# Two PSUM banks in one exponential: a softmax step on ScalarE, its bias operand and its semaphores

## The chip, the core and the metric

One core of one Trainium2 chip. The metric is the device time of one execution in microseconds (us). The engines are PE (TensorE: matmuls and transposes, with PEld for its weight loads), ACT (ScalarE), DVE (VectorE), POOL (GpSimd) and SP (SyncE, which issues DMAs). Work passes from one to the next through semaphores.

## The reference

Two token sequences of 2048, width 256, are normalised. To each token are added the output of an attention with 16 heads of 16 columns and relative positions, and that of a mixture of experts. The attention is what matters here:

```
scores = einsum('bhld,bhrd->bhlr', Q, K) * scale + einsum('bhld,lrd->bhlr', Q, rel_k)
attn = softmax(scores, axis=-1)
out = einsum('bhlr,bhrd->bhld', attn, V) + einsum('bhlr,lrd->bhld', attn, rel_v)
```

The inputs are fp32. The kernel holds the exponentials as a sum of two fp16 parts, a high and a low one, so that PE can multiply them in fp16.

## The kernel before, in words

`project` makes the planes of Q, K and V, `attend` does the attention, `mix` the experts. Only `attend` is changed. It works on 32 heads (2 sequences of 16) with 16 query blocks of 128 rows each: 512 units u; the block within its head is c = u % 16. Every engine walks through the same steps k, and in step k each does its part of a different unit, by the lags `LAG_S, LAG_A, LAG_X, LAG_PV = 3, 4, 5, 6`. The order inside a step is written out by hand in each engine's `step`; an engine does its work strictly in that order.

A unit has 2048 keys, which are four groups of 512, taken in `GROUP_ORDER = (0, 2, 1, 3)`; e counts them in that order. Pair 0 is e = 0 and 1, pair 1 is e = 2 and 3. The path of a unit:

- PE, `score_banks` (L918): raw scores into four rotating PSUM banks. DVE, `search_bank` (L1146 with the relative part, L1150 without) and `maximum` (L1160, L1162): the largest score of each row.
- ACT, `maximum_low` (L1091); PE, `max_rows` (L932, L933): the maximum is put in a row beside the queries; ACT, `query_rows` (L1101): that goes to SBUF as q_max.
- PE, `turned_scores` (L952, L960), twice per unit, once for each pair: the scores once more, keys on the partitions, less the maximum. L952 transposes the relative part, 0 to 5 tiles of a pair by the block; L960 adds the products. e even goes into one PSUM bank, e odd into another, so each pair uses the same two banks.
- ACT, `exponentials` (L1077): one for each e, PSUM to the fp32 buffer `pt_full[e]`.
- The high part: DVE for e = 0, 1 (L1170), ACT for e = 2, 3 (L1085). The low part is the difference: POOL for e = 0, 1, 2 (L850), DVE for e = 3 (L1178). A group that is partly near the diagonal and partly far takes two instructions.
- PE, `values` (L984): probabilities times V. PE, `rel_values` (L1011): the relative values of the half head before, an eighth in each step; in the first step of a half, where c is 0 or 8, all its four quarters come at the end of the step, else two come between the pairs. Then `pick_values` (L1026) once in a half head.
- For later units ACT also copies the relative products out of PSUM (`rel_evac`, L1069), two copies per step. POOL prepares a head's V parts (L835 to L839), two per step while c is 2 to 5 in the turning, and adds up the output of a half head.

The order in a step, shortened to what counts here. PE: turned pair 0, scores, relative products, two quarters of relative values, values e = 0, 1; turned pair 1, scores, `max_rows`, values e = 2, 3, two quarters of relative values. ACT: exponentials 0 and 1, `maximum_low`, two copies, exponentials 2 and 3, `query_rows`, high parts 2 and 3. DVE: search two banks, low part e = 3 of the unit before, high parts 0 and 1, search two banks, `maximum`. POOL: low parts 0, 1, 2, then its other work.

The waits that the change touches. A turned bank e may be written when the exponential two places before, on the same bank, is done (L947 to L949). The exponential of e waits for its own bank to be turned, and for the low part of the same e in the unit before, which reads the same `pt_full[e]` (L1073 to L1076, `wait_low` at L728). The high parts wait for their e's exponential (L1082, L1167).

Of the kernel before, what the change touches and what calls it, by code (L numbers as in the profile page):

```python
# [547 lines left out]
def attend(nc, hbm, keep):  # L548

    with ExitStack() as ctx:  # L550
# [20 lines left out]
        ident_scaled = sb("ident_scaled", [P, P], BF16)  # L571
        q_max = [sb(f"q_max{i}", [P, P], FP16) for i in range(2)]
        ident_half = sb("ident_half", [P, P], FP16)
        exp_bias = sb("exp_bias", [P, 1])
        pt_full = [sb(f"pt_full{i}", [P, CH]) for i in range(E)]
        pt_near = [sb(f"pt_near{i}", [P, 2, HALF_C, REL_BLOCKS, P], FP16) for i in range(2)]
        pt_far = sb("pt_far", [P, 2, CH], FP16)
        rel_out = sb("rel_out", [P, HALF_C, SHIFT_GROUPS, SHIFTS])
# [3 lines left out]
        inv_sum = [sb(f"inv_sum{i}", [P, HALF_C, 1]) for i in range(2)]  # L582
        o_sum = [sb(f"o_sum{i}", [P, HALF_C, DK]) for i in range(2)]
        out = [sb(f"out{i}", [P, HALF_C, DK]) for i in range(2)]
        psum = [ctx.enter_context(nc.psum_tensor(f"pb{i}", [P, CH], FP32)) for i in range(8)]
        score_ps, x_ps, r_ps = psum[:BANKS], psum[BANKS:BANKS + 2], psum[7]
        o_ps = psum[6][:, 0:HALF_C * VW]

        s_qin = [sem(f"b_queries{i}") for i in range(2)]
        s_kin = [sem(f"b_keys{i}") for i in range(2)]  # L590
# [301 lines left out]
        def _(pe):  # L892
# [43 lines left out]
            def turned_scores(it, u, pair):  # L936

                c, b = u % NB, (u // NB) % 2
                if pair == 0:

                    pe.wait_ge(s_q, it * STEP + u + 1)
                steps = (2 * pair, 2 * pair + 1)
                near = {}
                for e in steps:
                    g = GROUP_ORDER[e]
                    near[e] = [blk for blk in range(4 * g, 4 * g + 4) if kind_of(c, blk) == MID]
                    if 4 * u + e >= 2 and (near[e] or e % 2):  # L947

                        pe.wait_ge(s_exp, it * (4 * STEP) + 4 * u + e - 1)  # L949
                    for blk in near[e]:  # L950
                        col = (blk - c - window(c)[0]) * P
                        nc.tensor.matmul(x_ps[e % 2][:, (blk - 4 * g) * P:(blk - 4 * g + 1) * P],  # L952
                                         skewed[u % 4][:, col:col + P], keep["ident"][:, :], is_transpose=True,
                                         start=(blk == near[e][0]), stop=False)
                for i in range(4):
                    for e in steps:
                        g = GROUP_ORDER[e]
                        tile, blk = g // 2, 4 * g + i
                        col = (blk - tile * NB // 2) * P
                        ins = nc.tensor.matmul(x_ps[e % 2][:, i * P:(i + 1) * P],  # L960
                                               k_stack[b][tile_rows(tile, STACK + 2), kind_of(c, blk), col:col + P],
                                               q_max[u % 2][tile_rows(tile, STACK + 2), :],
                                               start=(i == 0 and not near[e]), stop=(i == 3))
                        if i == 3:
                            ins.then_inc(s_x[e % 2], 1)
# [94 lines left out]
        @block.scalar  # L1060
        def _(act):
            def rel_evac(it, k, n):

                act.wait_ge(s_g, it * (2 * STEP) + 2 * k + n + 1)
                if n == 0 and k >= 2:

                    act.wait_ge(s_gw[k % 2], stored(it, k - 2))
                half = RELN // 2
                nc.scalar.copy(rel[k % 2][:, n * half:(n + 1) * half], bank_of("rel", k, n)[:, 0:half]).then_inc(s_ge, 1)  # L1069

            def exponentials(it, u, e):

                act.wait_ge(s_x[e % 2], it * (2 * STEP) + 2 * u + e // 2 + 1)  # L1073
                if u >= 1:

                    wait_low(act, it, u - 1, e)  # L1076
                nc.scalar.activation(pt_full[e][:, :], x_ps[e % 2][:, :], ACT.Exp, bias=exp_bias[:, 0:1]).then_inc(s_exp, 1)  # L1077

            def high_part(it, u, e):

                c, g = u % NB, GROUP_ORDER[e]
                act.wait_ge(s_exp, it * (4 * STEP) + 4 * u + e + 1)  # L1082
                wait_pt_free(act, it, u, e)
                for a, z, near in pieces(c, g):
                    ins = nc.scalar.copy(pt_piece(c, 0, a, z, near), pt_full[e][:, (a - 4 * g) * P:(z - 4 * g) * P])  # L1085
                ins.then_inc(s_ha, 1)

            def maximum_low(it, u):

                act.wait_ge(s_rm, it * (2 * STEP) + 2 * u + 2)  # L1090
                nc.scalar.activation(max_columns(u, 1), max_columns(u, 0), ACT.Identity,  # L1091
                                     bias=neg_max[:, u % 2:u % 2 + 1], scale=-1.0).then_inc(s_nm, 1)

            def query_rows(it, u):

                act.wait_ge(s_mt, it * STEP + u + 1)
                if u >= 2:

                    for s in s_x:
                        act.wait_ge(s, it * (2 * STEP) + 2 * (u - 1))  # L1100
                nc.scalar.copy(q_max[u % 2][:, :], bank_of("max", u, 0)[:, 0:P]).then_inc(s_q, 1)  # L1101

            act.wait_ge(s_const, 5)

            def step(it, k):
                turning = exists(it, k - LAG_X)
                if turning:
                    exponentials(it, k - LAG_X, 0)
                    exponentials(it, k - LAG_X, 1)
                if exists(it, k - LAG_A):  # L1110
                    maximum_low(it, k - LAG_A)
                if exists(it, k):
                    for n in range(2):
                        rel_evac(it, k, n)
                if turning:
                    exponentials(it, k - LAG_X, 2)
                    exponentials(it, k - LAG_X, 3)
                if exists(it, k - LAG_A):
                    query_rows(it, k - LAG_A)
                if turning:  # L1120
                    high_part(it, k - LAG_X, 2)
                    high_part(it, k - LAG_X, 3)

            pipeline(act, step)

        @block.vector
        def _(dve):
# [36 lines left out]
            def high_part(it, u, e):  # L1164

                c, g = u % NB, GROUP_ORDER[e]
                dve.wait_ge(s_exp, it * (4 * STEP) + 4 * u + e + 1)  # L1167
                wait_pt_free(dve, it, u, e)
                for a, z, near in pieces(c, g):
                    ins = nc.vector.tensor_copy(pt_piece(c, 0, a, z, near), pt_full[e][:, (a - 4 * g) * P:(z - 4 * g) * P])  # L1170
                ins.then_inc(s_hd, 1)
# [43 lines left out]
            nc.vector.memset(q_stack[1][:, :], 0.0).then_inc(s_pre, 1)  # L1215
            nc.vector.tensor_copy(ident_half[:, :], keep["ident"][:, :]).then_inc(s_const, 1)
            nc.vector.tensor_scalar(ident_scaled[:, :], keep["ident"][:, :], 1.0 / MAX_SCALE, None, ALU.mult).then_inc(s_const, 1)
            nc.vector.memset(exp_bias[:, :], PROB_SCALE_LN).then_inc(s_const, 1)
            for parts in max_parts:
                nc.vector.memset(parts[:, :], 0.0).then_inc(s_const, 1)  # L1220
            dve.wait_ge(s_const, 5)

            def step(it, k):
                a, t = k - LAG_S, k - LAG_X
# [673 lines left out]
```

## Time and profile before

| | |
|---|---|
| three runs | 3463.78, 3464.99, 3466.43 us; median 3464.99 |
| profiled execution | span 3463.7 us from the first to the last instruction; no other time is listed for it |
| mean granted TensorE clock | 0.953; 1.00 in the attention stage |
| PE busy | 3194.2 us, 92% |
| DVE busy | 2813.3 us, 81% |
| ACT busy | 2634.6 us, 76%; exponentials (L1077) 1313.5 us in 2048 instructions |
| POOL busy | 2262.5 us, 65%; low parts (L850) 1857.7 us in 1984 |

How to read it: the attention stage runs from about 185 us to about 2890 us, in heads of about 84 us. Busy times are shares of the whole span, and an average over stages with different limits. Matmuls are pipelined and their ends are modelled: each is shown for some 0.2 us, and the next may start long before that end. In a row of the timeline the two first numbers are the start and the time to the end of the last instruction of the row, both in us; xN says how many instructions of the same kind follow each other in it; what stands in square brackets is idle time before it and who ended it.

### The profile page before, as it was taken

What the parts mean: (1) busy time and instruction counts of PE and PEld (TensorE: products, weight loads), DVE (VectorE), ACT (ScalarE), POOL (GpSimd) and SP (SyncE); (2) the same over time, 40 slices, a digit from 0 to 9 for tenths busy, and PEclk for the clock granted to TensorE, in tenths of its full rate; (3) what the DMA queues carried; (4) which work ended last, traced back from release to release, by engine and by line L of the source; (5) the groups of instructions that cost most, each with busy time, mean ns of one, the idle gap of its engine ahead of it and who ended that gap; (6) DMA issues with size and microseconds to landing.
All of it is one profiled execution on the core that took longest, in us unless ns stands there. A gap on an engine that the chain in (4) does not pass through costs nothing. (4 is left out here: it accounts for less than half of the span.)

```text
span 3463.7 us, 165894 instructions
## 1 busy us (share of the span) xinstructions
PE 3194.2 (92%) x64918; PEld 2524.8 (73%) x64918; DVE 2813.3 (81%) x7853; ACT 2634.6 (76%) x5852; POOL 2262.5 (65%) x2526
## 2 busy tenths in 40 slices
PE   7589999999999999999999999999999996999990
PEld 4357777777777777777777777777777785579980
DVE  6479999999999999999999999999999986534443
ACT  3288888888888888888888888888888893234440
POOL 0167777777777777777777777777777774700006
PEclk9779999999999999999999999999999997589995
DMA  7776666666666666666666666666666664712224
GB/s 212 228 230 216 221 220 221 221 221 224 218 221 224 221 223 224 222 218 224 221 223 224 223 217 221 224 224 221 224 218 222 222 217 161 239 51 69 62 62 145
DMA packets 356374, 701.28 MB, mean 202 GB/s; under 512 B 59545, under 2 KB 168706, under 8 KB 355346
## 3 DMA queue, kind: packets, MB, share of 16 engines
q1 hardware_dynamic: 349458, 673.92, 60.3%
q0 software_dynamic: 6144, 16.79, 1.5%
q8 instruction: 518, 8.49, 1.1%
q14 instruction: 254, 2.08, 0.2%
HBM read 343.02 MB, written 347.46 MB: 199 GB/s over the span
## 5 line engine op out<-in xcount | busy, mean ns | idle before, releaser
L850 POOL TENSOR_TENSOR pt_near<-pt_full,pt_near 128x512 f16<-128x512 f32 (+3 forms) x1984 | 1857.7, 965 | 583.8 <-DVE pt_near L1170 583.8
L1077 ACT ACTIVATE pt_full<-pb,exp_bias 128x512 f32<-128x512 f32 x2048 | 1313.5, 688 | 305.7 <-PE pb L960 183.9
L1011 PEld LDWEIGHTS pb<-pt_near,table_high 128*128 128x128 f16 x18432 | 794.6, 97 | 145.1 <-issue 106.4
L1011 PE MATMUL pb<-pt_near,table_high 128*128 128x64 f16 (+6 forms) x18432 | 884.8, 187 | 15.7 <-DVE rel_out L1203 14.6
L1150 DVE TENSOR_REDUCE part_max<-pb 128x1 f32<-128x512 f32 (+3 forms) x1376 | 771.2, 574 | 131.0 <-PE pb L918 130.0
L1011 PE MATMUL pb<-pt_near,table_low 128*128 128x64 f16 (+6 forms) x9216 | 851.4, 187 | 0.0
L1011 PEld LDWEIGHTS pb<-pt_near,table_low 128*128 128x128 f16 x9216 | 772.7, 97 | 0.0
L1146 DVE CUSTOM_DVE_ANT_0 near_sum<-pb,skewed 128x512 bf16<-128x512 f32 (+3 forms) x1216 | 675.6, 571 | 109.4 <-PE pb L918 85.0
L952 PE MATMUL pb<-ident,skewed 128*128 128x128 f32 x3840 | 621.6, 285 | 20.5 <-ACT q_max L1101 19.2
L1170 DVE CAST pt_near<-pt_full 128x512 f16<-128x512 f32 (+3 forms) x1280 | 532.3, 466 | 0.3 <-PE pb L984 0.3
L984 PE MATMUL pb<-v_head,pt_near 128*128 128x33 f16 x13440 | 507.2, 178 | 9.1 <-POOL pt_near L850 5.5
L984 PEld LDWEIGHTS pb<-v_head,pt_near 128*128 128x128 f16 x13440 | 431.6, 96 | 48.3 <-POOL pt_near L850 31.0
L1069 ACT COPY rel<-pb 128x384 f32<-128x384 f32 x1024 | 437.6, 486 | 37.2 <-PE pb L901 32.4
L952 PEld LDWEIGHTS pb<-ident,skewed 128*128 128x128 f32 x3840 | 409.0, 141 | 49.0 <-ACT q_max L1101 32.2
L1085 ACT CAST pt_near<-pt_full 128x512 f16<-128x512 f32 (+3 forms) x896 | 426.5, 527 | 0.0
L918 PE MATMUL pb<-k_stack,q_stack 48*128 48x512 f16 (+3 forms) x2592 | 402.0, 336 | 24.3 <-DVE part_max L1146 18.0
L960 PE MATMUL pb<-q_max,k_stack 50*128 50x128 f16 x8192 | 409.8, 220 | 15.6 <-ACT pt_full L1077 13.6
L960 PEld LDWEIGHTS pb<-q_max,k_stack 50*128 50x128 f16 x8192 | 232.5, 95 | 183.9 <-issue 137.9
L1479 POOL DMA_INDIRECT stage<-y_slots_scratch,slot x64 | 60.6, 947 | 366.4 <-DMA y_slots_scratch<-y_group 347.2
L1178 DVE TENSOR_TENSOR pt_far<-pt_full,pt_far 128x512 f16<-128x512 f32 (+3 forms) x416 | 293.8, 706 | 0.0
L1085 ACT CAST pt_far<-pt_full 128x512 f16<-128x512 f32 (+3 forms) x416 | 247.0, 594 | 0.0
L901 PE MATMUL pb<-rk_stack,q_stack 48*128 48x384 f16 x1024 | 179.9, 326 | 39.2 <-DMA q_stack<-planes_scratch 30.5
(182 smaller groups left out, 4063.3 us busy)
## 6 DMA issues: line engine op xcount, KB each, us to landing
skewed<-rel_scratch SPq DMA_DIRECT2D x256, 576.0 KB, 5.3
rel_scratch<-rel SPq DMA_DIRECT2D x416, 319.5 KB, 3.4
rel_scratch<-rel SPq DMA_DIRECT2D x320, 320.0 KB, 2.8
skewed<-rel_scratch SPq DMA_DIRECT2D x64, 512.0 KB, 4.6
skewed<-rel_scratch SPq DMA_DIRECT2D x64, 448.0 KB, 4.3
k_stack<-planes_scratch SPq DMA_DIRECT2D x192, 96.0 KB, 4.7
planes_scratch<-planes SPq DMA_DIRECT2D x64, 256.0 KB, 2.3
rel_scratch<-rel SPq DMA_DIRECT2D x64, 256.0 KB, 2.7
```

The lines of the kernel that those rows point to most:

```text
L850: ins = nc.gpsimd.tensor_tensor(pt_piece(c, 1, a, z, near), pt_full[e][:, (a - 4 * g) * P:(z - 4 * g) * P], pt_piece(c, 0, a, z, near), AL ...
L918: ins = nc.tensor.matmul(ps[:, a - bank * CH:z - bank * CH], q_stack[b][tile_rows(tile), c * P:(c + 1) * P], k_stack[b][tile_rows(tile), k ...
L952: nc.tensor.matmul(x_ps[e % 2][:, (blk - 4 * g) * P:(blk - 4 * g + 1) * P], skewed[u % 4][:, col:col + P], keep["ident"][:, :], is_transpo ...
L960: ins = nc.tensor.matmul(x_ps[e % 2][:, i * P:(i + 1) * P], k_stack[b][tile_rows(tile, STACK + 2), kind_of(c, blk), col:col + P], q_max[u ...
L984: ins = nc.tensor.matmul(o_ps[:, i * VW:(i + 1) * VW], src[:, cols], rhs, start=(blk == 0 and part == 0), stop=(blk == NB - 1 and part == 1))
L1011: ins = nc.tensor.matmul(acc[:, c0:c1, :], keep[table][:, w:w + P], pt_near[half][:, part, c0:c1, d - M_LO, a * SHIFTS:(a + 1) * SHIFTS], ...
L1069: nc.scalar.copy(rel[k % 2][:, n * half:(n + 1) * half], bank_of("rel", k, n)[:, 0:half]).then_inc(s_ge, 1)
L1077: nc.scalar.activation(pt_full[e][:, :], x_ps[e % 2][:, :], ACT.Exp, bias=exp_bias[:, 0:1]).then_inc(s_exp, 1)
L1085: ins = nc.scalar.copy(pt_piece(c, 0, a, z, near), pt_full[e][:, (a - 4 * g) * P:(z - 4 * g) * P])
L1146: ins = nc.vector.tensor_tensor_reduce(out=near_sum[:, col:col + z - a], in0=src, in1=skewed[k % 4][:, col:col + z - a], scale=1.0, scalar ...
L1150: ins = nc.vector.tensor_reduce(best, src, axis=AX.X, op=ALU.max)
L1170: ins = nc.vector.tensor_copy(pt_piece(c, 0, a, z, near), pt_full[e][:, (a - 4 * g) * P:(z - 4 * g) * P])
```

## The change

The two turned banks become one PSUM tensor of two banks, `x_pair`, and the four `pt_full` buffers become two of twice the size. One ACT instruction takes the exponentials of both banks of a pair. It waits for both banks to be turned, and for the low parts of both e in the unit before. The constant in the exponent, 12 ln 2, was a column in SBUF and is now an immediate. `s_exp` counts pairs: PE waits once, at the start of a pair, for the whole pair before; the high parts wait for their pair.

```
-        exp_bias = sb("exp_bias", [P, 1])
-        pt_full = [sb(f"pt_full{i}", [P, CH]) for i in range(E)]
+        pt_pair = [sb(f"pt_full{i}", [P, 2, CH]) for i in range(E // 2)]
+        pt_full = [pt_pair[e // 2][:, e % 2, :] for e in range(E)]
...
-        psum = [ctx.enter_context(nc.psum_tensor(f"pb{i}", [P, CH], FP32)) for i in range(8)]
-        score_ps, x_ps, r_ps = psum[:BANKS], psum[BANKS:BANKS + 2], psum[7]
-        o_ps = psum[6][:, 0:HALF_C * VW]
+        score_ps = [ctx.enter_context(nc.psum_tensor(f"pb{i}", [P, CH], FP32)) for i in range(BANKS)]
+        x_pair = ctx.enter_context(nc.psum_tensor("px", [P, 2, CH], FP32))
+        x_ps = [x_pair[:, i, :] for i in range(2)]
+        o_ps = ctx.enter_context(nc.psum_tensor("po", [P, CH], FP32))[:, 0:HALF_C * VW]
+        r_ps = ctx.enter_context(nc.psum_tensor("pr", [P, CH], FP32))
...
-                    if 4 * u + e >= 2 and (near[e] or e % 2):
-                        pe.wait_ge(s_exp, it * (4 * STEP) + 4 * u + e - 1)
+                    if 2 * u + pair >= 1 and e % 2 == 0:
+                        pe.wait_ge(s_exp, 2 * u + pair)
...
-            def exponentials(it, u, e):
-                act.wait_ge(s_x[e % 2], it * (2 * STEP) + 2 * u + e // 2 + 1)
-                if u >= 1:
-                    wait_low(act, it, u - 1, e)
-                nc.scalar.activation(pt_full[e][:, :], x_ps[e % 2][:, :], ACT.Exp, bias=exp_bias[:, 0:1]).then_inc(s_exp, 1)
+            def exponentials(it, u, pair):
+                for i in range(2):
+                    act.wait_ge(s_x[i], 2 * u + pair + 1)
+                    if u >= 1:
+                        wait_low(act, it, u - 1, 2 * pair + i)
+                nc.scalar.activation(pt_pair[pair][:, :, :], x_pair[:, :, :], ACT.Exp, bias=PROB_SCALE_LN).then_inc(s_exp, 1)
...
-                act.wait_ge(s_exp, it * (4 * STEP) + 4 * u + e + 1)
+                act.wait_ge(s_exp, 2 * u + e // 2 + 1)
...
                 if turning:
                     exponentials(it, k - LAG_X, 0)
-                    exponentials(it, k - LAG_X, 1)
...
                 if turning:
-                    exponentials(it, k - LAG_X, 2)
-                    exponentials(it, k - LAG_X, 3)
+                    exponentials(it, k - LAG_X, 1)
...
-                dve.wait_ge(s_exp, it * (4 * STEP) + 4 * u + e + 1)
+                dve.wait_ge(s_exp, 2 * u + e // 2 + 1)
...
-            nc.vector.memset(exp_bias[:, :], PROB_SCALE_LN).then_inc(s_const, 1)
```

The waits for the set-up's constants (`s_const`) count four instead of five.

## Rows read from the trace of the kernel before

**Rows 1.** Span, and busy time by engine, clock and DMA from 400 to 2800 us.

```profile
core 0 of [0], span 3463.7 us
...
core 0: us, PE busy (x) PEld busy (x) DVE busy (x) ACT busy (x) POOL busy (x), PEclk, DMA share, GB/s
400.00:2800.00 2400.00, 2326.59 (x54457) 1852.12 (x54453) 2185.51 (x6323) 2128.52 (x4815) 1866.45 (x2104) 1.00 0.68 221
```

**Rows 2.** List of waits: who waited for whom, us in total, times, longest.

```profile
ACT pt_full L1077 <- PE pb L960: 183.9, 333, 1.5
ACT pt_full L1077 <- POOL pt_near L850: 103.6, 197, 1.0
PE pb L952 <- ACT q_max L1101: 19.2, 95, 0.9
```

**Rows 3.** Timeline of PE and ACT, end of block 9 of a head.

```profile
1502.70 0.20 PE L1011 MATMUL pb<-pt_near,table_high 128*128 128x16 f16 x2
1502.75 0.17 PE L1011 MATMUL pb<-pt_near,table_low 128*128 128x16 f16 x1
1502.89 0.33 PE L952 MATMUL pb<-ident,skewed 128*128 128x128 f32 x1
...
1502.57 0.27 ACT L1101 CAST q_max<-pb 128x128 f16<-128x128 f32 x1
```

**Rows 4.** Groups of ACT by shape: busy us, mean ns, idle before.

```profile
L1077 ACT ACTIVATE pt_full<-pb,exp_bias 128x512 f32<-128x512 f32 x2048 | 1313.5, 688 | 305.7 <-PE pb L960 183.9 <-POOL pt_near L850 103.6 <-DVE pt_far L1178 0.3
...
L1085 ACT CAST pt_near<-pt_full 128x512 f16<-128x512 f32 x416 | 260.8, 645 | 0.0
...
L1085 ACT CAST pt_near<-pt_full 128x128 f16<-128x128 f32 x160 | 50.8, 317 | 0.0
...
L1536 ACT COPY y_group<-pc 128x512 f32<-128x512 f32 x39 | 22.8, 585 | 3.1 <-PE pc L1802 3.1
```

**Rows 5.** Block 8: timeline of ACT, POOL and PE, and busy times in its rest.

```profile
1493.04 1.27 ACT L1077 ACTIVATE pt_full<-pb,exp_bias 128x512 f32<-128x512 f32 x2
...
1492.01 1.30 POOL L850 TENSOR_TENSOR pt_near<-pt_full,pt_near 128x256 f16<-128x256 f32 x2
...
1493.78 0.66 PE L952 MATMUL pb<-ident,skewed 128*128 128x128 f32 x4
...
1494.37:1497.91 3.54, 3.54 (x93) 3.26 (x92) 3.46 (x15) 3.23 (x8) 2.16 (x4) 1.00 0.85 309
...
1496.26 0.30 ACT L1101 CAST q_max<-pb 128x128 f16<-128x128 f32 x1
```

**Rows 6.** Block 4: timeline of POOL, ACT and DVE.

```profile
1469.11 2.27 POOL L850 TENSOR_TENSOR pt_near<-pt_full,pt_near 128x512 f16<-128x512 f32 x2
...
1471.47 0.69 ACT L1077 ACTIVATE pt_full<-pb,exp_bias 128x512 f32<-128x512 f32 x1 [0.43 <-POOL pt_near L850]
...
1471.92 0.90 DVE L1170 CAST pt_near<-pt_full 128x512 f16<-128x512 f32 x1
...
1476.26 0.29 DVE L1150 TENSOR_REDUCE part_max<-pb 128x1 f32<-128x128 f32 x1 [1.15 <-PE pb L918]
```

**Rows 7.** Block 2: timeline of DVE and ACT around pair 1.

```profile
1461.61 0.68 DVE L1178 TENSOR_TENSOR pt_far<-pt_full,pt_far 128x512 f16<-128x512 f32 x1
...
1462.17 1.26 ACT L1077 ACTIVATE pt_full<-pb,exp_bias 128x512 f32<-128x512 f32 x2
```

**Rows 8.** Block 8 of the last head but one: POOL and PE.

```profile
2756.09 1.30 POOL L850 TENSOR_TENSOR pt_near<-pt_full,pt_near 128x256 f16<-128x256 f32 x2
...
2757.86 0.44 PE L952 MATMUL pb<-ident,skewed 128*128 128x128 f32 x2
```

**Rows 9.** Block 0: POOL's low part of the block before, PE's pair 1.

```profile
1532.80 1.30 POOL L850 TENSOR_TENSOR pt_near<-pt_full,pt_near 128x128 f16<-128x128 f32 x2
...
1534.94 0.40 PE L960 MATMUL pb<-q_max,k_stack 50*128 50x128 f16 x8 [0.42 <-ACT pt_full L1077]
```

**Rows 10.** Block 15: POOL's low parts of block 14, PE's pair 1.

```profile
1526.88 2.33 POOL L850 TENSOR_TENSOR pt_near<-pt_full,pt_near 128x512 f16<-128x512 f32 x2 [1.44 <-DVE pt_near L1170]
...
1530.24 0.31 PE L952 MATMUL pb<-ident,skewed 128*128 128x128 f32 x1
```

More of the change, by code:

```diff
@@ L1101, in query_rows @@
                 nc.scalar.copy(q_max[u % 2][:, :], bank_of("max", u, 0)[:, 0:P]).then_inc(s_q, 1)
-            act.wait_ge(s_const, 5)
+            act.wait_ge(s_const, 4)
             def step(it, k):
@@ L1217, in _ @@
             nc.vector.tensor_scalar(ident_scaled[:, :], keep["ident"][:, :], 1.0 / MAX_SCALE, None, ALU.mult).then_inc(s_const, 1)
-            nc.vector.memset(exp_bias[:, :], PROB_SCALE_LN).then_inc(s_const, 1)
             for parts in max_parts:
                 nc.vector.memset(parts[:, :], 0.0).then_inc(s_const, 1)
-            dve.wait_ge(s_const, 5)
+            dve.wait_ge(s_const, 4)
             def step(it, k):
```

## The prediction

> **What bounds the kernel now.** I read the shares of a long stretch first, then the list of waits, then single instructions. The span is 3463.7 us; the 2400 us between 400 and 2800, attention at its steady pace, hold PE busy for 97%, DVE 91%, ACT 89%, POOL 78%, at a granted clock of 1.00 [rows 1]. From that alone one would say that PE is the bound and that a shorter ACT buys nothing. The list of waits seems to agree: PE waits for q_max for 19.2 us in all [rows 2]. But a matmul is shown busy until its modelled end, so a short stall hides behind the one before it; starts must be compared. At the end of query block 9 PE starts its last L1011 matmuls 0.03 apart, the last at 1502.75, and then the next block's first transpose only at 1502.89; ACT's copy of q_max ends at 1502.84 [rows 3]. So 0.14 - 0.03 = 0.11 us there is a wait for ACT. The two engines run a ring: PE turns pair 1 of a block, ACT takes its two exponentials and then copies q_max, and only then may PE begin the next block. A shorter ACT pays on that ring, but only until PE's own work closes the gap.
>
> The second thing to see is what the exponentials wait for: PE (183.9 us), and POOL's subtraction (103.6 us in 197 waits [rows 2]), since an exponential may overwrite its buffer only when the low part of the block before has been taken from it. Which bank that wait is for decides this change.
>
> **The change part by part.** *Length of one joint exponential.* One of 512 columns takes 688 ns; casts of 512 and 128 columns take 645 and 317, so a column costs 0.854 ns; a copy of 512 columns out of PSUM, with no bias operand, takes 585 [rows 4]. 1024 columns are then 585 + 437 = 1.02 us if the operand's cost goes, 688 + 437 = 1.13 if it stays; less than the bare copy is excluded, as every column still passes. I take 1.03, nearest to the copy, which like the new instruction reads PSUM without the operand. A pair takes 1.27 today [rows 5]. Saved: 0.24 us on each of 1024 pairs, 246 us of ACT's time, of which only what lies on the ring counts.
>
> *Hand-over times.* An exponential starts 0.09 after the POOL instruction it waits for (end 1471.38, start 1471.47 [rows 6]); PE starts 0.05 after the ACT instruction it waits for (1502.84, 1502.89 [rows 3]).
>
> *The gain.* q_max can come 0.24 earlier, so the stall of 0.11 goes in each of the seven blocks 9 to 15, which look alike: 0.77 us per head at most. In blocks 1 to 3 nothing is won, because the joint pair 1 must also wait for DVE's low part of the fourth bank. In block 2 that ends at 1462.29, so the pair would run from 1462.38 to 1463.41; today it ends at 1463.43 [rows 7]. Blocks 4 to 6 are paced by POOL, which there also prepares the next head's values: ACT sits idle 0.43 for it inside pair 0 [rows 6]. The joint pair 0 would end there at 1471.47 + 1.03 = 1472.50 against 1472.16. PE turns pair 1 later for it, but POOL's queue, which sets the pace, does not wait for that: nothing won, nothing charged.
>
> *The cost.* PE needed only the first exponential of a pair to start turning the next pair; now it needs both, and the joint one cannot start before POOL's low parts of both banks are done. Block 8: the first exponential starts at 1493.04 and, at 0.69, ends at 1493.73; PE turns pair 1 from 1493.78. POOL's second low part ends at 1492.01 + 1.30 = 1493.31 [rows 5]. New: 1493.31 + 0.09 + 1.03 + 0.05 = 1494.48, so PE is 0.70 late, and all it has left in the step stands behind that wait: the scores DVE searches next, the maximum's rows, the values, the relative values. I looked for slack that could absorb it. From 1494.37 to the next block at 1497.91 PE has none (3.54 of 3.54 busy); q_max was ready at 1496.56, 1.35 before its use [rows 5]; and all relative values stand at the end of this step, so nothing is there to do while PE waits. What is queued behind the joint wait on ACT (the maximum's low part, two copies) moves by 1494.43 - 1494.31 = 0.12, covered by PE's own 0.70. The same rows stand in the last head but one: 2757.39 + 1.17 = 2758.56 against 2757.86 [rows 8], again 0.70. I charge 0.70 for each of the 32 heads.
>
> Block 0 has the same wait: POOL ends at 1534.10, PE would start at 1535.27 against 1534.94 [rows 9], 0.33 late.
>
> *What eats the gain.* POOL's low parts of a block follow PE's scores of that block through DVE, so a lead that PE wins reaches POOL one block later, and the pair wait takes some of it back. In block 15 POOL ends at 1529.21, PE would start at 1530.38 against 1530.24 [rows 10]: 0.14 late without any lead, more with one. The blocks between lie alike with less; I put 0.20 on them, an estimate. Per head the gain that stays is 0.77 - 0.14 - 0.33 - 0.20 = 0.10.
>
> *The small edits, together.* DVE's high part of a first bank waits for 1.03 instead of 0.69. The tightest place is block 4, where DVE comes at 1471.92 and would be held until 1472.55; it idles 1.15 later in that step [rows 6], which covers this. The dropped constant, its memset and a semaphore count lie in the set-up, once: nothing. The PSUM tensors are only named and placed anew: nothing.
>
> *Sum.* 32 x (0.70 - 0.10) = 19 us. The profiled execution has a span of 3463.7, which would become 3483. The median of the three runs, 3464.99, stands 1.3 above that span, so 3484.
>
> **A rule against the change.** In block 8 PE starts on the first bank 0.05 after that bank's exponential ended, while the second still runs [rows 5]. The Trainium skill, PSUM — Partial Sum Buffer, section "PSUM bank collisions raise a hardware error", asks to guard PSUM with semaphores by bank and quadrant; by that rule a bank may be handed back as soon as its own reader is done, as before, and one guard for two banks gives that away. By the rule the sum holds the 0.70 in block 8; were a pair guard free, it would hold the gain alone.
>
> **The rivals.** *Faster.* One mechanism: the pair wait in block 8 falls away because POOL's second low part of block 7 comes at least 0.70 earlier relative to PE. Then the seven stalls are won whole: 32 x 0.77 = 25 us, 3440; with half of that kept, 3452. For it: that low part stands behind DVE, and where the two engines' work is interleaved otherwise it could move. Against: both take their work in a fixed order, and nothing ahead of it in that stretch becomes shorter. It decides when the price of block 8 falls below what blocks 9 to 15 win. The Trainium skill, Advanced Engine Details and Errata, section "The Read-Write Bubble", says that the bubble between instructions is exposed, and advises large tiles and reading several PSUM banks in one instruction; by that rule alone this case is the likely one, and the trace agrees with it on the 0.24 saved per pair, not on who waits.
>
> *No change.* The lead is not eaten: 0.77 won against 0.70 paid, 32 x 0.07 = 2 us, 3463. For it: the stalls are plain in rows 3. Against: rows 9 and 10.
>
> *Slower still.* The immediate saves nothing and the joint instruction takes 1.13. Then block 8 costs 0.80, blocks 0 and 15 cost 0.10 more each, and of the wait for DVE in blocks 1 to 3 (0.08 each by rows 7) some 0.10 stays: 0.80 - 0.10 + 0.20 + 0.10 = 1.0 per head, 32 us, 3497.
>
> *Not what it says.* Two banks in one instruction run as two passes, 1.27 per pair: nothing is won (-0.77 becomes 0), and blocks 8, 0 and 15 pay 0.94, 0.57 and 0.38, about 1.9 per head, 61 us, 3526. Against: the 0.854 ns per column of rows 4 leave no second start.
>
> **How the numbers follow.** Forecast 0.60, its own range 3474 to 3493 (a net gain kept of 0.4 to a loss of 0.2); faster 0.15; no change 0.13; slower still 0.10; two passes 0.02. The range takes in all but the last and most of the faster case: 3455 to 3498. About 0.2% (7 us) is what a measurement can tell from no change. Slower by over 0.2%: 0.60 + 0.10 + 0.02 = 0.72; within 0.2%: 0.13; faster: 0.15.
>
> **What would show it.** Exponentials of 128x1024 at 1.02 to 1.05 us, 1024 of them, and ACT's busy time down by some 240 us; ACT's idle time for POOL above 103.6, and some for DVE, where there was none to speak of; in block 8 of each head PE idle before pair 1, near 0.5 shown, and pair 1 starting 1.1 after the joint exponential began; the first transposes of the blocks after 9 right behind the L1011 before them. I am wrong if block 8 shows no such gap, if PE makes it up before the next head, or if blocks 9 to 15 keep a growing lead.

## The result, and the profile after

The changed kernel takes 3478.55 us, the median of 6 runs (3476.7 to 3478.8), against 3465.61 for 6 runs of the kernel before beside them: ratio 1.0037, interval 1.0025 to 1.0048. It is slower by 13 us, where 19 were forecast; 3478.55 lies in the range. The profiled execution has a span of 3477.0 us, 13.3 more than before.

The profile page's totals by engine (busy us, share of the span, instructions), and the busy times of the stretch from 400 to 2800 us (columns as in [rows 1]):

```profile
PE 3168.1 (91%) x64918; PEld 2523.3 (73%) x64918; DVE 2821.4 (81%) x7852; ACT 2403.9 (69%) x4828; POOL 2252.0 (65%) x2526
```

```profile
400.00:2800.00 2400.00, 2292.84 (x54226) 1843.00 (x54226) 2185.58 (x6297) 1912.93 (x3884) 1847.63 (x2095) 1.00 0.68 220
```

ACT has lost 231 us of work over the span and some 9 points of its share in the steady stretch. PE, the engine that was nearly full, is busy 34 us less in the same 2400 us: it waits more. The granted clock stays at 1.00, so no clock stands behind the difference.

ACT's exponentials by shape, and the lines of the list of waits that answer to [rows 2] (who waited for whom, us in total, times, longest):

```profile
L1080 ACT ACTIVATE pt_full<-px 128x1024 f32<-128x1024 f32 x1024 | 1048.5, 1024 | 550.0 <-POOL pt_near L852 264.2 <-PE px L962 248.2 <-DVE pt_far L1179 31.3
```

```profile
ACT pt_full L1080 <- POOL pt_near L852: 264.2, 378, 1.9
ACT pt_full L1080 <- PE px L962: 248.2, 432, 2.1
PE px L954 <- ACT pt_full L1080: 65.3, 127, 0.8
ACT pt_full L1080 <- DVE pt_far L1179: 31.3, 83, 1.3
PE px L962 <- ACT pt_full L1080: 22.7, 32, 1.7
```

A pair takes 1.02 us instead of 1.27 [rows 5]; ACT's wait for POOL went from 103.6 us in 197 cases [rows 2] to 264.2 in 378. Two waits of PE for the exponential are new at the head of the list: 127 of 65.3 us and 32 of 22.7 us, four per head and one per head. What the shorter instruction won, ACT now stands and waits.

Block 8 of a head, after (timeline of POOL, ACT and PE: start, time to the end, idle before in brackets; [rows 5] is the same place before):

```profile
1497.52 2.17 POOL L852 TENSOR_TENSOR pt_near<-pt_full,pt_near 128x384 f16<-128x384 f32 x3
...
1499.81 1.02 ACT L1080 ACTIVATE pt_full<-px 128x1024 f32<-128x1024 f32 x1 [0.60 <-POOL pt_near L852]
...
1500.89 0.66 PE L954 MATMUL px<-ident,skewed 128*128 128x128 f32 x4 [0.69 <-ACT pt_full L1080]
```

POOL's second low part ends at 1499.69, the joint exponential starts 0.12 later and runs to 1500.83, and PE starts 0.06 behind it. PE's 0.69 of shown idle is the wait that the prediction put there.

**Where the time of a head went.** I cut a head into four stretches by events that both traces have (the first turned score of blocks 9, 2 and again 9, and the ends of POOL's low parts in blocks 2 and 6) and took means over 29 heads, in us:

| stretch | before | after |
|---|---|---|
| start of block 9 to start of block 2 of the next head | 45.57 | 45.66 |
| from there to the end of POOL's first low part of block 2 | 4.97 | 4.97 |
| from there to the end of its second low part of block 6 (POOL hardly idles) | 24.00 | 23.72 |
| from there to the start of block 9 (holds block 8) | 9.75 | 10.35 |

The sum rises by 0.41, and 32 x 0.41 = 13.1 us is the whole difference of the spans. So the price is paid around block 8 (+0.60), the stretch where blocks 9 to 15 should have won more than block 0 pays back won nothing (+0.09: blocks 9 to 15 together take 0.09 less, blocks 0 and 1 together 0.18 more), and the stretch that POOL paces became 0.28 shorter. The experiments go by these three numbers.

### The profile page after: what moved, and what is told of

The parts are those of the page before. It is cut to its first block and busy times, and to the rows that moved or that the text cites. A ratio compares the mean times of both kernels' runs of the same rounds, so it can differ in the third digit from the quotient of the medians.

```text
span 3477.0 us, 164871 instructions
## 1 busy us (share of the span) xinstructions
PE 3168.1 (91%) x64918; PEld 2523.3 (73%) x64918; DVE 2821.4 (81%) x7852; ACT 2403.9 (69%) x4828; POOL 2252.0 (65%) x2526
## 5 line engine op out<-in xcount | busy, mean ns | idle before, releaser
L1080 ACT ACTIVATE pt_full<-px 128x1024 f32<-128x1024 f32 x1024 | 1048.5, 1024 | 550.0 <-POOL pt_near L852 264.2
L1013 PE MATMUL pr<-pt_near,table_high 128*128 128x64 f16 (+6 forms) x18432 | 883.8, 187 | 19.8 <-DVE rel_out L1204 15.0
L1013 PEld LDWEIGHTS pr<-pt_near,table_high 128*128 128x128 f16 x18432 | 793.6, 97 | 147.3 <-issue 107.0
L1013 PE MATMUL pr<-pt_near,table_low 128*128 128x64 f16 (+6 forms) x9216 | 850.4, 187 | 0.0
L1013 PEld LDWEIGHTS pr<-pt_near,table_low 128*128 128x128 f16 x9216 | 771.8, 96 | 0.3 <-issue 0.3
L954 PE MATMUL px<-ident,skewed 128*128 128x128 f32 x3840 | 627.0, 286 | 74.7 <-ACT pt_full L1080 65.3
L986 PE MATMUL po<-v_head,pt_near 128*128 128x33 f16 x13440 | 499.0, 178 | 2.2 <-POOL pt_near L852 1.8
L954 PEld LDWEIGHTS px<-ident,skewed 128*128 128x128 f32 x3840 | 409.0, 141 | 106.4 <-ACT pt_full L1080 83.2
L986 PEld LDWEIGHTS po<-v_head,pt_near 128*128 128x128 f16 x13440 | 429.5, 96 | 30.1 <-issue 23.9
L962 PE MATMUL px<-q_max,k_stack 50*128 50x128 f16 x8192 | 410.1, 220 | 23.0 <-ACT pt_full L1080 22.7
```

The lines of the kernel that those rows point to most:

```text
L962: ins = nc.tensor.matmul(x_ps[e % 2][:, i * P:(i + 1) * P], k_stack[b][tile_rows(tile, STACK + 2), kind_of(c, blk), col:col + P], q_max[u ...
L986: ins = nc.tensor.matmul(o_ps[:, i * VW:(i + 1) * VW], src[:, cols], rhs, start=(blk == 0 and part == 0), stop=(blk == NB - 1 and part == 1))
L1013: ins = nc.tensor.matmul(acc[:, c0:c1, :], keep[table][:, w:w + P], pt_near[half][:, part, c0:c1, d - M_LO, a * SHIFTS:(a + 1) * SHIFTS], ...
L1080: nc.scalar.activation(pt_pair[pair][:, :, :], x_pair[:, :, :], ACT.Exp, bias=PROB_SCALE_LN).then_inc(s_exp, 1)
```

## The experiments

Each was timed beside the kernel before, which took 3466.2, 3464.0 and 3464.0 us in the three groups of runs; runs of different groups, and the changed kernel, are therefore compared by their ratios to it.

### The parts of the change, one at a time

**The immediate alone**, single exponentials and waits as before:

```diff
-nc.scalar.activation(pt_full[e][:, :], x_ps[e % 2][:, :], ACT.Exp, bias=exp_bias[:, 0:1]).then_inc(s_exp, 1)
+nc.scalar.activation(pt_full[e][:, :], x_ps[e % 2][:, :], ACT.Exp, bias=PROB_SCALE_LN).then_inc(s_exp, 1)
```

> The kernel before, with one part of the change: the constant as an immediate; single exponentials, all waits as before. Theory (the operand's cost, not the second instruction, is most of the length that is saved): one exponential at about 0.59 us instead of 0.688, a pair at 1.08 to 1.20, q_max earlier by 0.07 to 0.19, the stall of 0.11 in blocks 9 to 15 gone in part or whole with no pair wait to pay: 3440 to 3458 us. Rival (the saving comes from fusing, the operand costs nothing): pair still 1.27, 3466.

Measured: 3432.70 us (3431.26 to 3435.47), ratio 0.9907 [0.9892, 0.9922]: 31 us faster, more than either theory gave. Its exponentials by shape, and then its timeline at the end of a block (the place of [rows 3]):

```profile
L1077 ACT ACTIVATE pt_full<-pb 128x512 f32<-128x512 f32 x2048 | 1144.4, 598 | 432.2 <-PE pb L960 255.5 <-POOL pt_near L850 155.0
```

```profile
1504.79 0.40 PE L960 MATMUL pb<-q_max,k_stack 50*128 50x128 f16 x8
1506.57 0.17 PE L1011 MATMUL pb<-pt_near,table_low 128*128 128x16 f16 x1
1506.59 0.31 PE L952 MATMUL pb<-ident,skewed 128*128 128x128 f32 x1
...
1505.22 1.08 ACT L1077 ACTIVATE pt_full<-pb 128x512 f32<-128x512 f32 x2 [0.50 <-PE pb L960]
1506.19 0.27 ACT L1101 CAST q_max<-pb 128x128 f16<-128x128 f32 x1
```

One exponential is 598 ns instead of 688, and two back to back take 1.08. Of the 0.24 that the joint instruction saves per pair, 0.18 is therefore the operand's, and only 0.06 comes from making one instruction of two. The pair starts 0.03 after the turned scores, and PE's next block starts 0.02 behind its last L1011 matmul: the stall of [rows 3] is gone. In the cut by stretches, block 9 to block 2 takes 44.80, which is 0.77 less than before, the prediction's 7 x 0.11. That it fits to the digit is luck: the seven stalls, ahead of blocks 10 to 15 and of block 0, do go, but so does one of 0.065 ahead of block 2, where the prediction saw no gain. Block 8's stretch is 0.09 shorter too.

**PE's half of the pair release**, single exponentials with the operand as before:

```diff
-if 4 * u + e >= 2 and (near[e] or e % 2):
+if 4 * u + e >= 2 and e % 2 == 0:
...
-    pe.wait_ge(s_exp, it * (4 * STEP) + 4 * u + e - 1)
+    pe.wait_ge(s_exp, 4 * u + e)
```

> The kernel before, with one part of the change: PE waits at the start of a pair for both exponentials of the pair before; ACT keeps two single exponentials, each with its own waits. Theory (the pair hand-over costs in block 8, where PE stands idle, and is partly paid back in blocks 1 to 7): PE starts pair 1 of block 8 at 1494.36 instead of 1493.78, 0.58 late, so +0.3 to +0.6 us per head, 3475 to 3484 us. Rival 1 (what costs is ACT's wait for both low parts, PE's hand-over is free): 3466. Rival 2 (what costs is the longer way from the turned scores to the joint exponential): 3466.

Measured: 3477.10 us (3473.51 to 3478.39), ratio 1.0032 [1.0021, 1.0043], 11 us slower. Block 8 in its timeline:

```profile
1498.03 1.27 ACT L1077 ACTIVATE pt_full<-pb,exp_bias 128x512 f32<-128x512 f32 x2
...
1499.35 0.33 PE L952 MATMUL pb<-ident,skewed 128*128 128x128 f32 x1 [0.48 <-ACT pt_full L1077]
```

PE now starts 1.32 after the pair began, where [rows 5] shows 0.74. The wait that the prediction named is there by itself: block 8's stretch rises by 0.44. Block 9 to block 2 falls by 0.17, so a part comes back. The edit bears on pair 1 of blocks 2 to 13 alone: in blocks 0, 1, 14 and 15 the even bank of pair 1 has no transposes, and PE waited for both exponentials already. These four take 5.93, 4.56, 4.91 and 4.79 here, and 5.93, 4.55, 4.91 and 4.79 before. So the prediction's "now it needs both" holds only for the blocks between.

**ACT's half**, the first exponential of a pair waiting for the low parts of both banks, PE's waits as before:

```diff
-wait_low(act, it, u - 1, e)
+for i in ((e, e + 1) if e % 2 == 0 else ()):
+    wait_low(act, it, u - 1, i)
```

> The kernel before, with one part of the change: ACT's first exponential of a pair waits for the low parts of both banks; the exponentials stay single, PE is handed each bank by itself. Theory: block 8's first exponential starts at 1493.40 instead of 1493.04 (0.36 late) and block 0's second ends 0.57 later, of which 0.4 counts: up to +0.75 us per head, less what blocks 1 to 7 pay back: 3473 to 3489 us. Rival 1 (this is the whole cost of the change and more, as nothing is won with it): over 3479. Rival 2 (the way to the exponential): 3466.

Measured: 3497.41 us (3496.18 to 3498.13), ratio 1.0090 [1.0076, 1.0104], 31 us slower, above the range expected; of the numbers expected only the rival's "over 3479" takes it in. The line of its list of waits, and block 8:

```profile
ACT pt_full L1078 <- POOL pt_near L850: 200.2, 369, 1.6
```

```profile
1508.66 2.17 POOL L850 TENSOR_TENSOR pt_near<-pt_full,pt_near 128x384 f16<-128x384 f32 x3
...
1510.95 1.27 ACT L1078 ACTIVATE pt_full<-pb,exp_bias 128x512 f32<-128x512 f32 x2 [0.54 <-POOL pt_near L850]
...
1511.70 0.44 PE L952 MATMUL pb<-ident,skewed 128*128 128x128 f32 x2 [0.29 <-ACT pt_full L1078]
```

ACT waits for POOL 369 times, 200.2 us in all, against 197 times and 103.6 us [rows 2]. Block 8's stretch pays 0.32. The larger price lies elsewhere: block 9 to block 2 takes 46.47, 0.90 more than before. It stands where block 8's does, ahead of pair 1, where PE waits for a pair 0 that started late: the mean gap of PE there, from one start to the next, grows by 0.42 in block 0, 0.21 in block 15 and 0.17 in block 14. A late q_max adds 0.32 ahead of block 2 and 0.09 ahead of block 12; ahead of the other blocks of the ring of [rows 3] that gap is about as before. Block 9 takes 0.18 less and gives a part back. The stretch that POOL paces is 0.25 shorter, nearly as in the changed kernel; with PE's half alone it is 24.05, with the immediate alone 23.98. So that gain belongs to this wait.

**The immediate with both halves**, everything but the joint instruction (the three diffs above together; the high parts still wait for their own bank alone):

> The kernel before with the immediate and with both pair waits of the change (ACT's first exponential waits for both low parts, PE waits for both exponentials of the pair before); the exponentials stay single. All of the change but the fusing. Theory (the parts add: the immediate -31 us, PE's pair wait +11, ACT's pair wait +31): 3470 to 3482 us, about where the changed kernel stands. Rival (the pair waits are cheap once the exponentials are short, and the fused instruction with its row of waits is what loses): 3436 to 3455 us.

Measured: 3485.74 us (3483.95 to 3487.42), ratio 1.0062 [1.0048, 1.0075], slower than the changed kernel. The single parts add up to -31 + 11 + 31 = +11 us and here they make 22. By stretches the block 8 part adds up (-0.09 + 0.44 + 0.32 = 0.67, measured 0.67) and POOL's nearly; the excess stands between block 9 and block 2, where -0.77 - 0.17 + 0.90 = -0.04 was due and +0.22 is measured. In the trace the excess lies ahead of pair 1 of block 10: PE's mean gap there is 0.31, and 0.02 to 0.03 before and with each part alone. Why the two waits make one there together stays open. Against this kernel the joint instruction itself is a gain of 7 us by the profiled spans (3484.0 to 3477.0) and 9 by the ratios (1.0062 to 1.0037).

**The joint instruction with the constant as a column**, as before, the memset and its count put back:

```diff
-nc.scalar.activation(pt_pair[pair][:, :, :], x_pair[:, :, :], ACT.Exp, bias=PROB_SCALE_LN).then_inc(s_exp, 1)
+nc.scalar.activation(pt_pair[pair][:, :, :], x_pair[:, :, :], ACT.Exp, bias=exp_bias[:, 0:1]).then_inc(s_exp, 1)
```

> The changed kernel with the column operand in place of the immediate: the fusing alone. Theory (the operand costs about 0.09 us once per instruction): the joint exponential takes 1.10 to 1.13 instead of 1.024, blocks 8, 0, 2, 3, 10, 12 and 15 each start pair 1 some 0.09 later, and the ring, 0.20 + 1.12 against 0.03 + 1.27 before, wins nothing: 3490 to 3510 us. Rival (one operand per pair hides behind the waits): 3478 to 3484.

Measured: 3506.49 us (3505.42 to 3511.85), ratio 1.0122 [1.0106, 1.0137].

```profile
L1081 ACT ACTIVATE pt_full<-px,exp_bias 128x1024 f32<-128x1024 f32 x1024 | 1141.8, 1115 | 488.0 <-PE px L963 249.9 <-POOL pt_near L853 216.8 <-DVE pt_far L1180 15.6
```

1115 against 1024 ns: the operand costs 0.09 per instruction, at this length as at 512 columns. Fusing two banks without the immediate is 1.2% slower. The change is a gain of about 30 us by its small edit and a loss of more than 40 by its large one.

### What keeps the ring from gaining

With the stalls of 0.11 known to be worth some 0.77 per head, the question was why the changed kernel, whose pair is shorter still, gains nothing there. Its timeline at the end of a block 13:

```profile
1528.13 0.40 PE L962 MATMUL px<-q_max,k_stack 50*128 50x128 f16 x8
1529.90 0.17 PE L1013 MATMUL pr<-pt_near,table_low 128*128 128x16 f16 x1
1529.97 0.33 PE L954 MATMUL px<-ident,skewed 128*128 128x128 f32 x1
...
1528.73 1.02 ACT L1080 ACTIVATE pt_full<-px 128x1024 f32<-128x1024 f32 x1 [0.56 <-PE px L962]
1529.65 0.26 ACT L1104 CAST q_max<-pb 128x128 f16<-128x128 f32 x1
```

The turned scores end at 1528.53 and the exponential starts at 1528.73, 0.20 later, though ACT is idle and nothing else is late. In the kernel with the immediate alone the same step takes 0.03. Taken as the median over blocks 11, 13 and 14 of all heads it is 0.034 before and 0.204 after. The joint instruction waits for four things, two turned banks and two low parts, and the trace's records hold two separate semaphore instructions ahead of it, 0.14 and 0.08 before its start; the second bank's turned scores, the last to come, are waited for in the earlier of them.

**The low parts first**, the waits in another order:

```diff
+if u >= 1:
+    for i in range(2):
+        wait_low(act, it, u - 1, 2 * pair + i)
 for i in range(2):
     act.wait_ge(s_x[i], 2 * u + pair + 1)
-    if u >= 1:
-        wait_low(act, it, u - 1, 2 * pair + i)
```

> The changed kernel with the order of ACT's four waits turned round: the two low parts first, then the two banks of turned scores. The trace of the changed kernel shows the joint exponential 0.204 us after the turned scores, where a single one came 0.034 after. Theory (waits are worked off one after the other once the first is met, and this gives back 0.17 of the 0.24 won): the exponential starts 0.03 to 0.12 after the turned scores, the ring in blocks 9 to 15 closes to PE's own pace, 0.2 to 0.4 us per head won, 3466 to 3472 us. Rival (the 0.17 belongs to the two-bank instruction itself): still 0.2, 3478.

Measured: 3472.75 us (3468.75 to 3474.2), ratio 1.0015 [1.0006, 1.0024]: some 7 us better than the changed kernel by the ratios, but the delay went only from 0.204 to 0.170, not to the value expected. So now the low parts' count rode on the exponential and both turned banks stood ahead of it. Small as the step is, it takes away nearly all of PE's stall: the median gap ahead of blocks 12, 14 and 15 is 0.031 here, against 0.065 in the changed kernel and 0.025 with the immediate alone. An exponential that waits for POOL also starts earlier, 0.083 behind the low part instead of 0.115. Block 9 to block 2 takes 45.32.

**Fewer waits, the turned bank on the instruction**, one count that covers both low parts and the second bank alone, which is turned last:

```diff
-for i in range(2):
-    act.wait_ge(s_x[i], 2 * u + pair + 1)
-    if u >= 1:
-        wait_low(act, it, u - 1, 2 * pair + i)
+act.wait_ge(s_x[1], 2 * u + pair + 1)
+if u >= 1:
+    act.wait_ge(s_lo, 3 * (u - 1) + pair + 2)
+    if pair:
+        act.wait_ge(s_lv, u)
```

> The changed kernel with fewer waits before the joint exponential: the second bank of turned scores alone, listed first (PE finishes the first bank before it), then one count for POOL's low parts and for pair 1 the one for DVE's. The trace of the run with the low parts first shows two separate semaphore instructions that still follow the last turned score, the joint exponential 0.17 after it. Theory (each wait beyond the one that the exponential carries itself takes some 0.06 to 0.09 us when it is worked off late): the joint exponential follows the turned scores by 0.03 to 0.06, and the time is 3465 to 3473 us, the block 8 gap staying at 0.6 to 0.7. Rival (two-bank reads start later by themselves): 0.15 or more, 3472 to 3479.

Measured: 3469.39 us (3467.45 to 3472.19), ratio 1.0016 [1.0007, 1.0025]. End of a block 13:

```profile
1607.33 0.40 PE L962 MATMUL px<-q_max,k_stack 50*128 50x128 f16 x8
1609.10 0.17 PE L1013 MATMUL pr<-pt_near,table_low 128*128 128x16 f16 x1
1609.12 0.42 PE L954 MATMUL px<-ident,skewed 128*128 128x128 f32 x2
...
1607.79 1.03 ACT L1081 ACTIVATE pt_full<-px 128x1024 f32<-128x1024 f32 x1 [0.47 <-PE px L962]
```

The exponential starts 0.06 behind the turned scores and PE's stall is gone. Block 9 to block 2 takes 45.36 instead of 45.66: the way in which the waits were written cost 0.30 per head there. POOL's stretch is 0.08 longer, so the head gains 0.22, or 7 us, which is what the ratios show (1.0037 to 1.0016). Block 8's stretch stays at 10.35. This is no more than the low parts first won, whose exponential still came 0.17 late. The delay cost time only as far as it made PE wait; with that stall closed, q_max merely lies ready sooner, 0.15 before its use here against 0.05 there.

### What the pair wait for the low parts costs in the changed kernel

**Two sets of the buffers**, so that a joint exponential waits for the low parts of two blocks ago, which are mostly long done:

```diff
-pt_pair = [sb(f"pt_full{i}", [P, 2, CH]) for i in range(E // 2)]
+pt_pair = [[sb(f"pt_full{i}_{j}", [P, 2, CH]) for i in range(E // 2)] for j in range(2)]
...
-if u >= 1:
+if u >= 2:
...
-        wait_low(act, it, u - 1, 2 * pair + i)
+        wait_low(act, it, u - 2, 2 * pair + i)
```

> The changed kernel with two sets of pt_full, by the unit's parity, so that a joint exponential waits for the low parts of two units before, long done; PE's hand-over by pairs stays. Theory (the joint wait for POOL's second low part is what makes block 8, 0, 10 and 15 late): block 8 starts pair 1 at about 1494.3 in the times of before, 0.5 late instead of 0.7, the others are no longer late, and blocks 4 to 7 come loose from POOL: 3445 to 3465 us. Rival (the coarse hand-over to PE is the cost by itself): 3472 to 3478.

Measured: 3459.89 us (3455.16 to 3461.3), ratio 0.9980 [0.9971, 0.9989]: faster than the kernel before.

```profile
ACT pt_full L1080 <- PE px L962: 362.3, 547, 2.2
ACT pt_full L1080 <- POOL pt_near L852: 48.0, 55, 2.1
PE px L954 <- ACT pt_full L1080: 12.7, 32, 0.7
```

The wait for POOL falls from 264.2 to 48.0 us. Block 9 to block 2 takes 44.99, 0.67 less than in the changed kernel; block 8's stretch 10.10; POOL's stretch is back at 24.00.

**Two sets and the fewer waits** (the last two diffs together):

> Both repairs together: two sets of pt_full, and the fewer waits. Theory (the two costs add, as one lies in blocks 8, 0, 10, 15 and the other on the ring): 0.2 to 0.4 us per head below the run with two sets alone, 3446 to 3455 us, with blocks 9 to 15 at PE's own pace. Rival (with the buffers free, the ring is no longer what ends last): 3458 to 3462.

Measured: 3436.35 us (3435.38 to 3437.2), ratio 0.9918 [0.9904, 0.9932]. Block 9 to block 2 takes 44.65, less than with the immediate alone, but block 8's stretch still 9.95 against 9.66 there, because PE still waits for both banks: its mean gap ahead of pair 1 of block 8 is 0.43, and 0.02 there. That is 10 us better than the range expected: block 9 to block 2 gains 1.01 where 0.67 + 0.30 was due, and the rest of the excess lies in the other two stretches; no run says why. With both of ACT's delays taken away, the joint instruction comes to where the immediate alone stands (the two intervals overlap); it gains 0.15 per head between block 9 and block 2 and loses 0.29 around block 8.

**Two sets with single exponentials**, with the operand and with the immediate:

> Control: the kernel before with two sets of pt_full, single exponentials with the column operand. Theory (the second set frees blocks 4 to 7 and nothing else, since before only those waited for POOL, and POOL sets their pace anyway): 3455 to 3466 us, and the run with both repairs is below it by what the shorter pair brings on the ring, 3 to 12 us. Rival (all that the two sets brought to the changed kernel comes from the buffers themselves): equal to or below the run with both repairs.

> The immediate and two sets of pt_full, single exponentials: is it faster than the immediate alone? Theory (single exponentials wait for POOL only where POOL sets the pace, so a second set buys nothing, as in the kernel before): 3428 to 3437 us, within noise of the immediate alone. Rival (the second set is worth what it was to the changed kernel, 19 us): 3410 to 3420.

Measured: 3468.17 us (3466.15 to 3472.11), ratio 1.0012 [1.0003, 1.0021], and 3437.78 (3431.95 to 3440.13), 0.9921 [0.9907, 0.9934]. The first lies 2 us above the range expected, the second 1 us. A second set is worth nothing where each bank is released by itself, so what it gave the joint kernel was the price of the pair wait and not a gain of its own. The lowest time of all is that of the immediate alone, 3432.70 us, the smallest edit; the two versions with the immediate and two sets are not told apart from it by their intervals.

## Why the prediction was right, and where its terms were off

The direction and the mechanism held; of the terms of the sum three were off, in part against each other. The forecast's own range, 3474 to 3493, held; the whole range also takes in no change and most of the faster case, and a result within it says little by itself.

*Length of one joint exponential.* 1.03 forecast, 1024 ns measured; ACT's busy time fell by 231 us where 246 were worked out. Right, but the prediction gave 0.24 per pair to the change as a whole. The copy without an operand, 585 ns beside 688 [rows 4], held the split already: some 0.10 per instruction is the operand's, and that part needs no pair release. The Trainium skill, ScalarE: Activation LUTs, section "What ACT_TABLE_LOAD costs", gives about 93 ns for each operand of this kind; 688 - 598 = 90 and 1115 - 1024 = 91 ns here agree with it.

*The cost in block 8.* 0.70 forecast; the stretch that holds it grew by 0.60 and block 8 itself by 0.67 (6.00 to 6.67). Right in place, cause and nearly in size. The two halves alone paid 0.44 and 0.32 there.

*The gain, and what eats it.* 0.77 at most less 0.67 eaten, 0.10 kept: measured, 0.09 lost. The 0.77 was about right for a shorter pair, as the immediate alone shows. The 0.67 was right in size: taking away the wait for the low parts wins 0.67 in this stretch. Of its places, PE's gap ahead of pair 1 grew by 0.25 in block 0 (0.33 forecast), by 0.20 in block 15 (0.14), and by 0.16 in block 10, which the prediction did not name but covered with its 0.20. The step that failed is the one on hand-over times: it took the start of an exponential behind its last producer from one place, 0.09 after POOL, and did not ask what four waits on one instruction do. The wait for the last turned score landed in a separate instruction and 0.17 was added, so that of the 0.24 saved only 0.07 reached q_max: the median gap of PE ahead of blocks 12, 14 and 15 fell from 0.135 to 0.065, not to 0.025 as with the immediate alone. The 0.04 that stayed, at seven places, is 0.28 of the 0.30 that fewer waits gave back. Written so, the same kernel keeps 45.57 - 45.36 = 0.21, and with the low parts first 0.25, over twice the forecast's 0.10.

*Blocks 4 to 6, "nothing won, nothing charged".* Wrong by 0.28 per head in the change's favour. POOL idles as long there as before (busy 23.00 of 24.00 us before, 22.71 of 23.72 after), so it was its instructions that became shorter. The groups of POOL by line show one of them, before and then after:

```profile
L861 POOL TENSOR_TENSOR out<-rel_sum,o_sum 128x128 f32<-128x128 f32 x64 | 42.2, 660 | 18.1 <-DVE rel_sum L1211 18.1
```

```profile
L863 POOL TENSOR_TENSOR out<-rel_sum,o_sum 128x128 f32<-128x128 f32 x64 | 29.6, 462 | 17.0 <-DVE rel_sum L1212 17.0
...
L852 POOL TENSOR_TENSOR pt_near<-pt_full,pt_near 128x512 f16<-128x512 f32 (+3 forms) x1984 | 1846.2, 959 | 608.6 <-DVE pt_near L1171 608.6
```

The same addition takes 660 ns or 462. It is 453 in the kernel with ACT's half alone and 664 with the immediate alone, so the wait for the low parts brings it about. These are means of two places per head; the one in this stretch went from 0.88 to 0.47 us. It is not the whole account: in the same stretch the low parts together become 0.35 shorter per head, and the multiplication behind the addition and the work on V 0.24 longer each. That POOL then meets DVE's work at another moment is my reading of it, and no run isolates that.

*The sum.* 0.60 per head forecast; 0.60 + 0.09 - 0.28 = 0.41 measured, 13 us instead of 19. That it came so near is in part luck: one stretch came out 0.19 worse than forecast, two others 0.10 and 0.28 better.

*The rivals.* The faster one asked for blocks 9 to 15 to win more than block 8 pays; the joint instruction reaches a time below that of before only with two sets of buffers. The two banks did not run as two passes (1024 ns). The rule of the Trainium skill, PSUM — Partial Sum Buffer, section "PSUM bank collisions raise a hardware error", to guard PSUM by bank and quadrant is there to keep accesses from colliding and says nothing of time; what the runs show beside it is the price of the coarser guard, 11 us alone. The advice of the Trainium skill, Advanced Engine Details and Errata, section "The Read-Write Bubble", to read several PSUM banks in one instruction saves 0.06 per pair here (1.086 for two back to back against 1.024) and some 7 us in all, less than either wait that it brings (11 and 31 us). So the prediction was wrong to say that the trace agrees with it on 0.24 per pair: 0.18 of that is the operand's.

## What to carry to other kernels

Price an edit that bundles two savings by the row of each: here three quarters of the shorter instruction came from an operand that could be dropped with nothing else changed. Before two banks or buffers are handled by one instruction, follow both releases, that of the producer and that of the buffer's last reader: each can cost more than the instruction saves, and a second buffer set removes only one of them. And where a hand-over lies on the path that ends last, look how its waits are written, and in which order: either way of rewriting them was worth 7 us here, and only the part of the delay that made the next engine wait counted.

## What the runs showed of the hardware beyond what I expected

The start of a pair behind its last turned score (medians over blocks 11, 13 and 14) goes by where that wait stands: 0.20 and 0.17 us where it is in a separate instruction ahead, in the two orders of the four waits; 0.07 for the joint exponential with three waits (pair 1) and this one on the instruction itself; 0.03 for the single exponential, with two waits as with three. The semaphores settle why the last two differ. The matmuls of the two banks are shown to end 0.003 apart, but the count of the first bank goes up 0.011 after the last shown end and that of the second 0.045 after it. The first single exponential waits for the first bank alone and starts 0.024 behind its count; the joint one with two sets and the fewer waits starts 0.022 behind the second's. So 0.03 of the 0.17 comes from waiting for the second bank at all, and the rest from where the waits stand.

Dropping a [128, 1] operand from an exponential saved 0.09 us, at 512 and at 1024 columns alike. And an addition on POOL of 128x128 took 462 or 660 ns, as a mean of two places, in kernels that issue it alike.
